# A fused attention and mixture-of-experts block: roots on ScalarE with new slots, and a GpSimd scatter queue that follows TensorE

## The edit

1. **Roots.** The two Newton chains and, in part one, the pow on GpSimd go. In their place ScalarE takes Sqrt (new steps hrt, rrt, std; the constants ln_eps and rms_eps come in as bias) and DVE one `reciprocal` each (hrn, rrn, rstd). The norms' sign is +1 in place of -1. The last stage keeps the pow.
2. **The transposed inverse.** It is no longer set to the identity on ACT (eyet) and patched on DVE (cpt0). A new step invt0 transposes the inverse on TensorE, and cpt0 is a copy on ACT.
3. **New slots** for all steps and the shared experts. Order per engine from kt of one chunk on: TensorE now has cs, kt, ts, kbt, proj0a, tr, at, aa, res, invt0, z1, to, inv1, wo, invt1, z2, proj0b, inv2, x1t, logits, proj1a, z3, invt2, proj1b, inv3, proj2a, invt3, z4, inv4, rank, proj3a, invt4, z5, proj2b, inv5, proj3b, xk. DVE has norm ahead of scan, cp4 ahead of key0 to key2, cp3 behind r3. ScalarE has spread, kt_c, kbt_c, eye, nat, osq, rrt, cpt0, zc1, to_c, cpt1, std, zc2, x1, x1t_c, tanh, silu0, and so on to silu3, sq3, hrt. S0's gate and up stand around chunk 7's cs; S1's second gate and its down projection and all of S2 stand behind chunk 7's rank. cs waits for p1 before its first half and for p2 before its second.
4. **GpSimd.** In part one 16 of a chunk's 32 scatters wait for a step of TensorE (`PACE`). In part two the second scatter of a quad waits for gate and up two steps on, the third for the transposes four steps on, the fourth for the down projection one step on.
5. **No address check.** The padding's rows go to 2048 sink rows ahead of the real ones, `y_dram` is longer by them, and DVE's max with K_SINK takes the place of an add.

```diff
+PACE = {0: ("qkv_mm", 12), 2: ("xk_mm", 2), 4: ("kt_mm", 3), 6: ("kbt_mm", 3), 8: ("at_mm", 3), 10: ("invt_mm", 11),
+        12: ("inv_mm", 11), 14: ("z_mm", 12), 16: ("x1t_mm", 2), 18: ("logit_mm", 2), 20: ("invt_mm", 13),
+        22: ("inv_mm", 13), 24: ("z_mm", 14), 26: ("rank_mm", 2), 28: ("z_mm", 15), 30: ("qkv_mm", 16)}
...
+            far = {"qkv_mm": (S.qkv_mm, 4), "xk_mm": (S.xk_mm, 1), "kt_mm": (S.kt_mm, 1), "kbt_mm": (S.kbt_mm, 1),
+                   "at_mm": (S.at_mm, 1), "invt_mm": (S.invt_mm, 5), "inv_mm": (S.inv_mm, 5), "z_mm": (S.z_mm, 5),
+                   "x1t_mm": (S.x1t_mm, 1), "logit_mm": (S.logit_mm, 1), "rank_mm": (S.rank_mm, 1)}
 
             def scatter(a, n):
                 i, k = n // TOPK, n % TOPK
+                if n in PACE:
+                    done, per = far[PACE[n][0]]
+                    pool.wait_ge(done, min(per * a + PACE[n][1], per * B))
...
-            for _, a, n in sorted([(a * CYCLE + AT["rstd"], a, -1) for a in range(B)]
-                                  + [(a * CYCLE + at, a, n) for a in range(B) for n, at in enumerate(SPREAD)]):
-                if n < 0:
-                    inverse_std(a)
-                else:
+            for a in range(B):
+                for n in range(NT * TOPK):
                     scatter(a, n)
...
+                    if i == 1:
+                        pool.wait_ge(S.gu_mm, min(m + 3, LAST))
+                    if i == 2:
+                        pool.wait_ge(S.xt_mm, turns(min(m + 4, LAST - 1)))
+                    if i == 3:
+                        pool.wait_ge(S.ye_mm, min(m + 2, LAST))
                     pool.indirect_dma_start(y_dram, bass.IndirectOffsetOnAxis(ap=go_to[:, t:t + 1], axis=0),
-                                            y_sb[q % YRING][:, i, :], None, bounds_check=B * L * PLACES - 1,
-                                            oob_is_err=False).then_inc(ys[q % YRING], 16)
+                                            y_sb[q % YRING][:, i, :], None).then_inc(ys[q % YRING], 16)
...
+                if op == "hrt":
+                    act.wait_ge(S.ss_done, NT * (a + 1))
+                    if a >= 1:
+                        act.wait_ge(S.hrn_done, a)
+                    act.activation(head_rt[:, :], head_ss[:, :], ACT.Sqrt).then_inc(S.hrt_done, 1)
...
+                for k in range(LEVELS - 1):
+                    if op == f"cpt{k}":
+                        act.wait_ge(S.invt_mm, (LEVELS - 1) * a + k + 1)
+                        if k == 0 and a >= 2:
+                            act.wait_ge(S.tr_mm, a - 1)
+                        act.activation(inv_t[n], fa[:, :], ACT.Copy).then_inc(S.invt_done, 1)
...
+                if op == "rrt":
+                    act.wait_ge(S.t_done, a + 1)
+                    if a >= 1:
+                        act.wait_ge(S.rrn_done, a)
+                    act.activation(rms_rt[:, :], rms_ss[:, :], ACT.Sqrt, bias=rms_eps[:, 0:1],
+                                   scale=1.0 / HD).then_inc(S.rrt_done, 1)
+                if op == "std":
+                    act.wait_ge(S.mv_done, a + 1)
+                    if a >= 2:
+                        act.wait_ge(S.rs_done, a - 1)
+                    act.activation(std[n][:, :], mean_var[n][:, :, 1], ACT.Sqrt, bias=ln_eps[:, 0:1]).then_inc(S.std_done, 1)
...
+                    dve.reciprocal(head_rn[:, :], head_rt[:, :]).then_inc(S.hrn_done, 1)
...
-                    dve.tensor_scalar(go_to[:, 4 * q:4 * q + 4], w_at[q % W_RING][:, :, 1], float(NOWHERE), None, ALU.add).then_inc(S.go_done, 1)
+                    dve.tensor_tensor(go_to[:, 4 * q:4 * q + 4], w_at[q % W_RING][:, :, 1],
+                                      const[:, K_SINK + 4 * (q % YRING):K_SINK + 4 * (q % YRING) + 4], ALU.max).then_inc(S.go_done, 1)
...
+                if op == "invt0":
+                    pe.wait_ge(S.nat_done, a + 1)
+                    pe.wait_ge(S.inv_done, LEVELS * a + 1)
+                    turned(fa, lambda i: blk(inv, i)).then_inc(S.invt_mm, 1)
...
-                    pe.wait_ge(S.p1_done, a + 1)
-                    pe.wait_ge(S.p2_done, a + 1)
                     pe.wait_ge(S.invt_done, (LEVELS - 1) * (a + 1))
                     for m, p in enumerate((p1, p2)):
+                        pe.wait_ge((S.p1_done, S.p2_done)[m], a + 1)
```

More of the change, by code:

```diff
@@ L63 @@
 WE = 2 * I + D
-NOWHERE = 1 << 20
+RING, YRING, W_RING = 4, 4, 6
+SINK = 4 * YRING * P
 K_ID = 0
@@ L81 @@
 K_CHUNK = K_UNIT + TILES
-K_ALL = K_CHUNK + 4
+K_SINK = K_CHUNK + 4
+K_ALL = K_SINK + 4 * YRING
 CYCLE = 145
-AT = dict(proj0a=14, proj0b=23, silu0=43, sq0=50, sum0=52, proj1a=45, proj1b=47, silu1=62, sq1=80, sum1=88, proj2a=61,
-          proj2b=65, silu2=96, sq2=104, sum2=108, proj3a=77, proj3b=100, silu3=107, sq3=109, sum3=112, seed=113,
-          newt0=114, newt1=124, newt2=125, norm=128, vb=172, kb=129, kt=133, kbt=139, eye=135, eyet=162, kt_c=141,
-          kbt_c=143, dot=178, at=145, aa=146, nat=156, cp0=153, cpt0=165, z1=160, zc1=163, inv1=170, cp1=175,
-          invt1=176, cpt1=182, z2=179, zc2=183, inv2=191, cp2=196, invt2=198, cpt2=203, z3=202, zc3=205, inv3=208,
-          cp3=216, invt3=219, cpt3=224, z4=217, zc4=223, inv4=234, cp4=236, invt4=239, cpt4=243, z5=238, zc5=247,
-          inv5=250, cp5=255, xk=263, g=264, p1=265, p2=268, cs=271, scan=272, spread=275, ts=276, y1=283, t1=285,
-          osd=287, tr=289, u=292, o=294, osq=295, rms=299, rnewt0=300, rnewt1=303, rnewt2=306, on=309, to=314,
-          to_c=318, res=296, wo=319, mom=322, rstd=326, shift=332, x1=338, x1t=339, x1t_c=344, logits=345, tanh=346,
-          sc=372, r0=358, r1=359, r2=360, r3=371, r4=373, r5=374, r6=375, r7=377, rank=380, r8=382, key0=385, key1=387,
-          key2=391)
@@ L99 @@
-SPREAD = (401, 405, 406, 407, 411, 412, 422, 424, 426, 427, 438, 442, 447, 456, 457, 461, 470, 474, 475, 476, 479, 494,
-          499, 501, 502, 508, 510, 511, 521, 534, 538, 541)
+AT = dict(proj0a=10, proj0b=63.4, proj1a=72.63, proj1b=81.59, proj2a=83.6, silu0=84.07, silu1=94.35, sq0=95.07,
+          sum0=98.78, sq1=99.62, sum1=100.9, proj3a=105.5, silu2=111.06, sum2=116.18, sq2=119.17, sum3=119.5,
+          proj2b=120.76, silu3=121.18, sq3=121.18, hrn=122.53, proj3b=125.62, norm=126.04, hrt=126.13, kb=138.58,
+          kt=139.09, kt_c=144.55, kbt_c=146.84, eye=150.63, kbt=151.31, nat=156.63, at=157.06, vb=162.04, cp0=169.9,
+          aa=170.06, invt0=177.24, z1=178.93, cpt0=179.94, zc1=182.22, cp1=182.32, inv1=189.16, cpt1=192.63,
+          invt1=193.57, z2=195.63, zc2=201.53, cp2=211.22, dot=211.6, inv2=214.1, z3=220.38, invt2=222.61,
+          inv3=227.14, cp3=227.21, zc3=229.26, cpt2=229.92, invt3=235.96, z4=237.48, cpt3=240.09, zc4=240.4,
+          cp4=241.31, cpt4=242.43, inv4=243.53, cp5=249.05, zc5=252.55, invt4=255.68, z5=260.41, g=262.29, p1=265.37,
+          inv5=266.04, p2=268.46, xk=274.5, scan=280.25, cs=282.45, y1=283.63, spread=284.81, ts=290.52, tr=301.4,
+          t1=303.98, osd=310.07, u=312.79, o=313.96, rms=316.06, rrn=317.48, on=317.68, res=318.25, osq=318.69,
+          rrt=321.15, mom=327.48, to_c=328.13, to=329.49, wo=337.19, rstd=338.24, std=339.95, shift=343.89, x1=348.63,
+          x1t_c=351.11, x1t=359.18, logits=360.31, r0=360.5, r1=365.74, tanh=367.14, r2=367.52, r3=371.52, r4=375.86,
+          r5=376.43, r6=376.6, r7=376.88, sc=379.11, r8=380.99, key0=386.62, key1=387.17, key2=387.63, rank=392.19)
```

108 lines of the change are left out of this document (45 added, 63 removed).

## The program it belongs to

```python
# 1. delta-rule attention, per sequence, in chunks of C = 64 tokens, 4 heads of 32
q, k, v = (silu(causal_conv4(x @ W)) for W in (Wq, Wk, Wv))
q, k = q / norm(q), k / norm(k)                 # per head
Kb, Vb = k * sigmoid(x @ Wb), v * sigmoid(x @ Wb)
A = Kb @ k.T                                    # summed over the heads
T = inverse of (I + tril(A, -1))                # by rows, C steps
W, U = T @ Kb, T @ Vb
# a scan over the chunks needs only the diagonal Sd of the state
u = U - W * Sd ;  o = q * Sd + (sum of q * k) * u
o = o * rsqrt(mean(o * o) + 1e-5) * g           # per head
x1 = layernorm(x + o @ Wo)
# 2. mixture of experts: 64 experts of width 88, 8 per token out of 4 of 8 groups, and a shared one of width 176
scores = sigmoid(x1 @ gate_w.T) ; choice = scores + bias ; pick the top 8 in the kept groups
y = sum over the 8 of weight * ((silu(x1 @ Wg) * (x1 @ Wu)) @ Wd)
out = layernorm(x1 + y + shared(x1))
```

## Baseline

| | |
|---|---|
| time, median of 3 runs | 868.43 us (867.42 to 872.18) |
| span of the profiled execution | 868.7 us |
| busy PE / PEld / DVE / ACT / POOL | 698.5 / 606.5 / 489.8 / 322.0 / 548.9 us |
| part one with its routing | to about 438 us |
| scatters of rows, of y | 256 and 272 |

### Profiler output for the unedited kernel

How to read it: one execution, slowest core, us unless ns; L and a number is a source line. 1 busy time by engine, 2 the same in 40 slices (tenths; PEclk the granted TensorE clock), 3 DMA queues, 4 the chain that set the end, 5 groups by cost and what they waited for, 6 DMA issues and landing times.

```text
span 868.7 us, 17014 instructions
## 1 busy us (share of the span) xinstructions
PE 698.5 (80%) x4968; PEld 606.5 (70%) x4968; DVE 489.8 (56%) x1679; ACT 322.0 (37%) x867; POOL 548.9 (63%) x558
## 2 busy tenths in 40 slices
PE   5689797979888786767799998999897888961395
PEld 3567676767676666644587898988797887960385
DVE  2437878787777777755756663444334433430275
ACT  2224233333424242313043564664545536420032
POOL 0000277777777777676777777777777777777241
PEclk9898989897979796959579998999989989895599
DMA  8202041414141413111354444444434434311695
GB/s 199 77 1 89 15 140 59 144 62 142 59 142 60 137 52 107 51 61 47 98 149 123 118 122 126 117 108 130 115 102 127 110 100 115 104 41 51 263 408 215
DMA packets 89949, 97.47 MB, mean 112 GB/s; under 512 B 21836, under 2 KB 73780, under 8 KB 89859
## 3 DMA queue, kind: packets, MB, share of 16 engines
q1 hardware_dynamic: 67043, 58.45, 23.5%
q0 software_dynamic: 20992, 36.74, 12.5%
q10 hardware_dynamic: 1824, 1.19, 0.5%
HBM read 55.02 MB, written 42.34 MB: 112 GB/s over the span
## 4 chain that ended last, share of the span: by engine, by line
PE 38%; DVE 22%; issue 15%; POOL 12%; DMA 7%; SPq 2%; ACT 2%; POOLq 0%; ACTq 0%; DVEq 0%
POOL y_dram L463 12%; DMA y_dram<-arena 4%; PE fa L1215 3%; PE fc L1140 3%; PE pb L1165 3%; PE pa L1165 2%; PE fb L1140 2%; PE ba L1145 2%; DMA arena<-y_dram 2%; DVE arena L720 2%; PE fa L1145 2%; PE bb L1140 1%; PE bb L1361 1%; PE ba L1361 1%; PE fb L1382 1%
## 5 line engine op out<-in xcount | busy, mean ns | idle before, releaser
L463 POOL DMA_INDIRECT y_dram<-arena x272 | 266.4, 979 | 83.4 <-issue 73.8
L444 POOL DMA_INDIRECT rows_dram<-rows x256 | 256.9, 1004 | 97.6 <-issue 76.4
L435 POOL TENSOR_TENSOR rstd<-var_eps,minus_half 128x2 f32<-128x2 f32 (+1 forms) x24 | 25.3, 1055 | 132.6 <-DVE var_eps L662 132.6
L618 ACT ACTIVATE arena<-weights 128x176 f32 x384 | 99.0, 337 | 13.8 <-DVE arena L1025 13.2
L1079 DVE TENSOR_TENSOR arena<-bb,arena 128x512 f32<-128x512 f32 x34 | 23.5, 691 | 75.5 <-DMA y_dram<-arena 70.9
L1140 PE MATMUL fb<-arena 128*128 128x128 f32 x384 | 53.7, 284 | 14.6 <-DVE arena L720 14.0
L1140 PEld LDWEIGHTS fb<-arena 128*128 128x128 f32 x384 | 48.8, 195 | 20.9 <-DVE arena L720 13.5
L1079 DVE TENSOR_TENSOR arena<-ba,arena 128x512 f32<-128x512 f32 x34 | 23.5, 690 | 67.1 <-DMA y_dram<-arena 63.3
L1140 PEld LDWEIGHTS fc<-arena 128*128 128x128 f32 x384 | 50.0, 197 | 15.2 <-ACT arena L522 7.7
L607 ACT ACTIVATE arena<-fb 88x512 f32<-88x512 f32 x39 | 23.1, 592 | 99.3 <-PE fc L1382 89.2
L1361 PE MATMUL bb<-weights,arena 88*128 x336 | 47.9, 293 | 14.4 <-DVE arena L1113 13.8
(11 more groups left out here) (295 smaller groups left out, 1472.6 us busy)
## 6 DMA issues: line engine op xcount, KB each, us to landing
arena<-y_dram SPq DMA_DIRECT2D x16, 1024.0 KB, 12.1
arena<-rows_dram SPq DMA_DIRECT2D x192, 76.0 KB
weights<-experts SPq DMA_DIRECT2D x16, 608.0 KB
arena<-rows_dram SPq DMA_DIRECT2D x128, 38.0 KB
y_dram<-arena POOLq DMA_INDIRECT x272
rows_dram<-rows POOLq DMA_INDIRECT x256, 2.3
xc<-x_chan SPq DMA_DIRECT2D x8, 256.0 KB, 3.9
x_res<-x_tok SPq DMA_DIRECT2D x8, 256.0 KB, 3.0
```

Source lines behind the costliest of these rows:

```text
L435: pool.tensor_tensor(rstd[b % 2][:, 0:tiles], var_eps[b % 2][:, 0:tiles], minus_half[:, 0:tiles], ALU.pow).then_inc(S.rstd_done, 1)
L444: pool.indirect_dma_start(rows_dram, bass.IndirectOffsetOnAxis(ap=slot_of(a)[:, i, k:k + 1], axis=0), rows[:, NT * a + i, :], None).then_i ...
L463: pool.indirect_dma_start(y_dram, bass.IndirectOffsetOnAxis(ap=go_to[:, t:t + 1], axis=0), y_sb[q % YRING][:, i, :], None, bounds_check=B ...
L618: ins = act.activation(w_here[n % 2][:, (parts(q) * i + h) * 2 * I:(parts(q) * i + h + 1) * 2 * I], weights[:, bass.ds(at[i], 2 * I)], ACT ...
```

## Timing with the edit

Faster: a run takes 3.7% less time than it did.

The changed kernel takes 836.74 us (median; 835.98 to 837.03), the kernel before 868.82 beside it: a ratio of 0.9626, 95% interval 0.9603 to 0.9649, so 3.7% faster. The prediction had 847.0 with a range of 834 to 866. The profiled execution's span is 835.2.

The account below looks back on a forecast made before the run. GpSimd's scatter queue, started by TensorE's chunk 7 routing, was taken as the bound: y scatters' start 441.4, stall 1.5, 272 steps 344.1 and last stage 59.8 gave 846.8 us; eight-in-ten range 834 to 866.

Parts of the forecast that it names:

- T0: Start of the y scatters on GpSimd, 459.64 before: chunk 7's routing plus 32 scatters; forecast at 441.4.
- GpSimd becomes the bound of part one: Rival: if TensorE needs 40.5 us a chunk, GpSimd's 41.7 decide; 836 us in all; chance 0.14.
- Roots (1): Roots moved from DVE to ScalarE: about 0.45 us in place of 2.8; DVE loses about 5 us a chunk.
- Tables (2): ScalarE's Sqrt may need two table loads a chunk, 2.56 us: hidden in steady chunks, 1.28 us in the last chunk.
- Slots and invt0 (3, 4): TensorE turns the inverse, +0.5 us; new slots cut its waits from 7 to about 5: -1.5 us a chunk.
- Clock (5): TensorE's clock may stay up with shorter idle times: 0 to -1.8 us a chunk, -0.9 taken.
- Drain (6): Chunk 7 from L1215 to the end of its rank: 39.4 us falls to 35.1.
- GpSimd as the bound (7): First-part waits: GpSimd keeps up, 41.7 of 42.5 us a chunk; chunk 7's scatters start 7.6 us after rank, +3.5.
- Shared experts behind rank (8): S1's down and all of S2 move behind chunk 7's rank; GpSimd stalls about 1.5 us (0 to 5).
- The order buys little: Rival: new waits replace old ones and the clock still falls, 44.4 us a chunk: 860 or 865 us; chance 0.25.
- Slower: the tables: Rival: Square outside Sqrt's set makes four table loads on ScalarE, 5.1 us a chunk: 883 us; chance 0.08.
- The waits do not do what they say: Rival: GpSimd's waits are all met when asked, chunk 7's scatters start 4.1 after rank: 843 us; inside the forecast's 0.53.

Follow-up runs that it names:

- experiment 4: The changed kernel with Copy or Identity in place of the three Sqrt, so the roots are left out: 835.86 us (0.9597).
- experiment 1: The changed kernel without GpSimd's waits of the first part (837.99 us), of the second (836.07), of both (837.32).
- no_waits_two: The changed kernel without GpSimd's three waits a quad in the second part: 836.07 us (0.9612).
- pow_no_waits: The changed kernel with the layer norm's root of part one back on GpSimd and without the waits of the first part: 851.17 us (0.9780).
- no_waits: The changed kernel without GpSimd's new waits in either part: 837.32 us (0.9626).
- experiment 5: The changed kernel with one part back at a time: the slots of before 879.46 us, Newton roots on DVE 880.23, layer norm's root on GpSimd 876.66.
- old_slots: The changed kernel with the slots of before for all steps and shared experts, roots still on ScalarE: 879.46 us (1.0092).

## Afterwards

### Why the prediction was right, and where it was off

The sum ran over T0 (441.4), a stall (1.5), 272 steps (344.1) and the last stage (59.8). Measured: 431.2, 0.6, 344.2 and 59.2. The span is 11.6 us under the sum (the median 10), and 10.2 of that is T0.

The time lies in the range because the range was drawn down to the rival's 836, not because the forecast's own mechanism set it. The likeliest case (0.53) had TensorE at 42.5 us a chunk set T0; what came is "GpSimd becomes the bound of part one", to which the text gave 0.14. The way to the gain was seen (T0, the check, nothing in the last stage), the engine that ends it was in the second place.

- *What TensorE waits for.* One reading is wrong: the 7.2 us before L1215 in the earlier trace rows are three waits, so 2.4 each and not 3.6. The sum of 7 a chunk stands all the same: 44.50 - 37.59 = 6.9 us of the earlier trace rows are idle.
- *Roots (1).* Right but for the hand-over. The reciprocal of the rms root starts after 0.45 us of idle time on average (3.6 us in 8, L791) and takes 0.25: 0.7 us, where the text took 0.45 in place of 2.8. DVE's work a chunk fell from 34.3 to 29.7 us (59.34 in the two chunks of the window).
- *Tables (2).* Three loads a chunk and not two: tanh and silu each loaded. They were hidden, as taken, as far as experiment 4 can tell. The load's price in the trace, 1283 ns, was right. The 2.66 us that the Trainium skill ("ScalarE: Activation LUTs", "What ACT_TABLE_LOAD costs") gives for every switch of the set, 1.38 of drain in it, is not seen: at 58.76 the load begins 0.02 us after the ACTIVATE before it ends, and the Sqrt follows 0.01 us behind the load.

```profile
58.32 0.42 ACT L509 ACTIVATE arena<-arena 128x256 f32<-128x256 f32 x1
58.76 1.28 ACT L515 ACT_TABLE_LOAD   x1
60.05 0.23 ACT L515 ACTIVATE head_rt<-head_ss 128x32 f32<-128x32 f32 x1
```

- *Slots and invt0 (3, 4).* Off. The sum had waits of 5 us a chunk left, it is some 4.2. The waits before L1140 into fb (1.7) are gone, that before cs is 1.8 (expected 1.5), those for the spread state and for o are 0.3 and 0.5 (were 1.2 and 0.65), and the new ones are one of 0.7 into fc for ScalarE's copy zc and 0.7 before the logits, as listed above.
- *Clock (5).* The term of -0.9 was half of its bound and should have been most of it. The prediction saw the mechanism: in the kernel before, L1215 took 3.56 us at the 1.2 GHz level; after, six of eight take 1.84 to 1.95 us, and only the two at 181.44 and 263.52 fall back (3.2 and 3.3 us; the window of the first was granted 0.55). The chunks that begin with a slow one take 41.5 us, the others 40.0 to 40.6.
- *The two together.* From chunk 0's cs to chunk 6's, TensorE's idle time a chunk fell from 6.9 to 4.2 us (forecast -2.0) and its busy time, invt0 included, from 37.8 to 36.6 (forecast -0.4). Either term was some 0.8 us too small.
- *So the chunk, 42.5,* was 40.7, close to the bound of 40.5 that the text kept open. It is the step that was off: had it been 40.7, the sum would have given rank(7) at 380.7 (measured 382.8) and T0 at 428.8 by TensorE, and the text's own comparison of 41.7 us on GpSimd against 42.5 would have turned round.
- *Drain (6).* 35.1 forecast, 382.77 - 345.34 = 37.4 measured. TensorE did lose the work of the shared experts there: it is busy 20.9 us of the stretch, before 30.3. But it idles 16.6 instead of 9.1, over half of it in one wait for DVE's routing, 3.0 before: the chain through DVE is as long with little for TensorE to do beside it.

```profile
PE br L1278 <- DVE picked L883: 8.4, 1, 8.4
```

- *GpSimd as the bound (7).* The prediction gave this 0.14. Its numbers: first scatter at about 98, T0 about 432, 836 in all; measured 98.75, 431.22 and 836.74. The 7.6 us between rank and chunk 7's first scatter were forecast, and 390.65 - 382.77 = 7.9 came. The wait for rank is there (0.61 us at 383.05), but without the waits chunk 7's first scatter still stands in a full queue (experiment 1). The waits as such cost nothing.
- *Shared experts behind rank (8).* A stall of 1.5 forecast (its own numbers, 90.5 against 88.6, give 1.9), one of 0.62 us found, at the quad it named (quad 8). The kernel before has one of 0.54 at the same place (501.28), which the prediction did not see: that is the 0.6 us that it put into the last stage instead.
- *Waits of the second part (9)* at nothing: right (experiment 1, no_waits_two).
- *Address check (10).* 5.1 us forecast; 4.9 in the kernel before and 5.1 to 6.0 in the kernel after. That the shape of a row makes the difference is excluded by both: the row was the same with and without.
- *The rivals.* "The order buys little": no, though with the old slots it would have been worse than that. "Slower: the tables": the loads are more than it assumed for tanh and silu, fewer than its four, and TensorE is no faster without them. "The waits do not do what they say": nearly so. Of the 128 in part one the first held the queue for some 3 us and four more for 0.9 together; all others were met when asked.

What the prediction did not see is how much the parts depend on each other. By ratios to the kernel before, the check out in each: the kernel before 0.9940; new slots with the new head and rms roots, the layer norm's root still on GpSimd, no waits, 0.9780; that root moved too, 0.9626; with the waits 0.9626. But the new roots in the old slots give 1.0100 (no waits), 14 us more than without them, and Newton's steps in the new slots (with the waits) 1.0122. A cut into parts that are priced one by one and added could not have given that. That the layer norm's root alone is worth some 14 us (851.2 to 837.3, from the one seat that was tried for it) was missed as well: the sum had 0.8 for it, once, in the drain. The traces of pow_no_waits and no_waits say where it lies: from the first row scatter to the first y scatter 346.3 us against 332.0, and the difference is seven roots of 1.06 us in the queue (7.4) and four waits for DVE's routing and variance (6.8).

Left open: how the 14 us of the new roots in the old slots divide. The two kernels differ in more than roots, as the new one also turns the inverse on TensorE. TensorE's waits there name DVE L724 (cp1 to cp5, 1.7 a time), DVE L734 (p1, 1.6) and ACT L532 (nat, 1.4). The last is the wait of invt0 from experiment 5 and may be most of it; that is not shown, as no kernel was run that moves one of them alone.

### What to carry to other kernels

An engine at 63% busy was full from its first scatter to its last: count an in-order queue by its starts (1.27 to 1.30 us here from scatter to scatter), not by its busy time over the span. Where two engines come out within a microsecond of each other per iteration, forecast from the slower of the two at both ends of the estimate. A step of the critical engine's chain should not stand in a queue behind paced bulk work: the waits that cost nothing in the changed kernel cost 25 us with one root of 1 us in that queue. And a hand-made order belongs to the durations that it was made for: with the instructions or the order alone exchanged, both kernels here were slower than the one before.

### What was not expected of the hardware

- The address check of an indirect scatter costs the queue some 20 ns each (979 and 983 ns with it, 958 to 962 without), in both kernels around it.
- A wait that is already met costs GpSimd only some 3 to 4 ns: three of them a quad moved the median of a scatter from 958 to 962.
- How many tables are loaded hangs on the order: behind a Sqrt, tanh loads a table (1283 ns) and the silu behind it another (27 loads in the changed kernel); with the silu first, tanh behind it loads none (22 in old_slots).
- The level of TensorE's clock differs between equal iterations: the same 16 matmuls, each time after 1.80 us of idle time, took 1.93 to 1.95 us in five of the chunks and 3.2 and 3.3 in the two at 181.44 and 263.52.
